# Linear attention: the split parts of q and k laid out in DRAM by segment and feature row

**Profile.** One profiled execution on the slowest core, in us unless ns is written; L12 is line 12 of the kernel. 1 busy time (PEld: TensorE's weight loads), 2 busy tenths in 40 slices (PEclk: granted clock), 3 DMA queues, 4 the chain that ended last, 5 costly groups with the idle time before them and its releaser, 6 DMA issues.

```text
span 1322.4 us, 21962 instructions
## 1 busy us (share of the span) xinstructions
PE 1191.1 (90%) x8248; PEld 559.7 (42%) x8248; DVE 718.5 (54%) x1421; ACT 907.4 (69%) x1315; POOL 443.5 (34%) x381
## 2 busy tenths in 40 slices
PE   5768989898799899979969999999999999989998
PEld 3435555555546466646621112222222222246665
DVE  2227777778669898778831122223322321277776
ACT  5204443333087787423349999999999999988984
POOL 3424665555045344475553000001000100045552
PEclk9888999999799999999979999999999999999999
DMA  9997999999110000004220101111111000000001
GB/s 266 143 129 128 150 159 149 143 138 137 19 48 1 1 1 0 1 32 132 76 66 25 41 25 33 33 35 46 33 33 33 25 25 25 1 1 17 33 33 48
DMA packets 74143, 81.52 MB, mean 62 GB/s; under 512 B 8240, under 2 KB 62256, under 8 KB 74032
## 3 DMA queue, kind: packets, MB, share of 16 engines
q1 hardware_dynamic: 74032, 80.06, 31.7%
HBM read 54.86 MB, written 25.17 MB: 61 GB/s over the span
## 4 chain that ended last, share of the span: by engine, by line
PE 19%; ACT 18%; issue 16%; POOL 4%; DVE 2%; ACTq 0%; POOLq 0%; DVEq 0%
ACT prob L1774 16%; PE psum L1276 4%; POOL prob L1537 4%; PE psum L1245 4%; PE psum L1755 3%; PE psum L1744 2%; PE psum L1716 2%; PE psum L1255 1%; DVE x L395 1%; PE psum L981 1%; PE psum L1263 0%; PE psum L1235 0%; ACT gate L1297 0%; PE psum L1454 0%; POOL k_stack L1542 0%
## 5 line engine op out<-in xcount | busy, mean ns | idle before, releaser
L1774 ACT ACTIVATE prob<-psum 128x1024 f32<-128x1024 f32 x512 | 472.2, 1229 | 4.0 <-PE psum L1744 1.3
L1755 PE MATMUL psum<-prob,v_all 128*32 128x512 f32 x2048 | 274.9, 608 | 0.0
L1744 PE MATMUL psum<-q_stack,k_stack 51*128 51x512 f16 x1024 | 188.1, 390 | 28.3 <-issue 5.2
L1744 PEld LDWEIGHTS psum<-q_stack,k_stack 51*128 51x128 f16 x1024 | 45.0, 93 | 299.4 <-ACT prob L1774 280.2
L1790 DVE STREAM_TRANSPOSE turned<-psum 128x512 f32<-128x512 f32 x32 | 22.9, 717 | 244.6 <-PE psum L1755 244.6
L961 PE MATMUL psum<-xT,w_first 128*128 128x512 f16 x512 | 121.4, 382 | 9.2 <-ACT gate L1002 4.9
L1171 POOL TENSOR_TENSOR total<-total,square_h 128x512 f32<-128x512 f32 x56 | 82.3, 1470 | 121.2 <-ACT square_h L1022 111.8
L548 PE MATMUL psum<-xT,w_qkvu 128*128 128x512 f32 x192 | 97.4, 636 | 9.2 <-DMA w_qkvu<-in_w_qkvu 9.2
L473 POOL TENSOR_TENSOR tq_diff<-tq_mag,tq_raw 128x512 f32<-128x512 bf16 x8 | 9.3, 1163 | 278.8 <-DVE tq_mag L460 278.8
L728 DVE TENSOR_TENSOR scored<-psum,decay 128x512 f32<-128x512 f32 x128 | 85.4, 680 | 30.4 <-PE psum L577 30.2
L1376 POOL TENSOR_TENSOR hidden<-gate 128x512 f32<-128x512 f32 x64 | 73.4, 1146 | 78.1 <-ACT gate L1297 71.8
(11 more groups left out here) (181 smaller groups left out, 2017.7 us busy)
## 6 DMA issues: line engine op xcount, KB each, us to landing
parts_dram<-parts SPq DMA_DIRECT2D x32, 384.0 KB, 3.7
q_stack<-parts_dram SPq DMA_DIRECT2D x96, 128.0 KB, 7.7
k_stack<-parts_dram SPq DMA_DIRECT2D x96, 128.0 KB, 8.5
parts_dram<-parts SPq DMA_DIRECT2D x32, 256.0 KB, 2.8
q_stack<-parts_dram SPq DMA_DIRECT2D x96, 64.0 KB, 2.1
k_stack<-parts_dram SPq DMA_DIRECT2D x96, 64.0 KB, 2.1
xT<-in_xT SPq DMA_DIRECT2D x8, 512.0 KB, 7.1
x<-in_x SPq DMA_DIRECT2D x4, 1024.0 KB, 10.9
```

Source lines behind the costliest of these rows:

```text
L1744: m = e.matmul(pairs[r][:, h * N:(h + 1) * N], A.k_stack[head_rows(h), s, pair, kb * P:(kb + 1) * P], A.q_stack[head_rows(h), s, pair, th ...
L1755: m = e.matmul(out_bank(n)[j * HP:(j + 1) * HP, :], v_all[:, b * TB + kb, unit * HU + j, :], A.prob[:, n % 3 * 2 + j // 2, j % 2 * N:(j % ...
L1774: e.activation(A.prob[:, buf, :], pairs[k % 3][:, :], ACT.Exp, scale=SCORE_SCALE).then_inc(signals["a_exp"], 1)
```

**Old kernel.**

- time, median of 3 runs (lowest, highest): 1324.22 us (1324.0, 1324.85)
- the profiled execution: its own time, its span: 1324.56 us, 1322.4 us
- busy over the span: PE, ACT, DVE, POOL: 90%, 69%, 54%, 34%
- linear attention (by the windows of the trace): up to about 353 us
- q_stack from parts_dram: 96 issues of 128 KB, median 7.7 us to landing
- k_stack from parts_dram: 96 issues of 128 KB, median 8.5 us to landing
- parts_dram from parts: 32 issues of 384 KB, median 3.7 us to landing
- mean time of one such issue on SyncE: 0.43 us (stacks), 0.37 us (parts)

**Computes.**

```python
qkvu = x @ W_qkvu.T
q, k, v, u = jnp.split(qkvu, 4, axis=-1)
q = _silu(to_heads(q)); k = _silu(to_heads(k)); v = to_heads(v)
...
    qkv_none_diag = jnp.einsum('bhmd,bhde->bhme', qi * q_decay, kv)
    qk = jnp.einsum('bhmd,bhsd->bhms', qi, ki) * diag_decay
    qkv_diag = jnp.einsum('bhms,bhse->bhme', qk, vi)
    kv_new = block_decay * kv + jnp.einsum('bhsd,bhse->bhde', ki * k_decay, vi)
...
o = o * jax.lax.rsqrt(jnp.mean(o * o, axis=-1, keepdims=True) + EPS)
return (u * o) @ W_out.T
```

**Modification.** The DRAM tensor of the parts is now indexed by segment, block, part, feature of the head, head and token. A block is written with three transfers, one for each part, where each of 128 rows of 512 tokens (1 KB) goes to its place. A stack's row, 8 heads of 512 tokens, is then one run of 8 KB in DRAM, and the read needs no rearrangement. What waits for a block's write counts three transfers.

```diff
-        part_d = [nc.dram_tensor("parts_dram0", [B, 2 * KB, PARTS, P, S], BF16, kind="Internal").ap(),
+        part_d = [nc.dram_tensor("parts_dram0", [SEGS, 2 * KB, PARTS, HD, HB, T], BF16, kind="Internal").ap(),
...
+        PART_OUT = 16 * PARTS
...
-                    act.wait_ge(f"lin_part{n % 3}", 16 * (n // 3))
+                    act.wait_ge(f"lin_part{n % 3}", PART_OUT * (n // 3))
...
-                    pool.wait_ge(f"lin_part{n % 3}", 16 * (n // 3))
+                    pool.wait_ge(f"lin_part{n % 3}", PART_OUT * (n // 3))
...
-                    b, t = divmod(s * T, S)
                     sp.wait_ge("qk_lo", n + 1)
-                    e.dma_start(part_d[0][b, blk, :, :, t:t + T].rearrange("c p t -> p c t"), L.parts[:, n % 3]).then_inc(signals[f"lin_part{n % 3}"], 16)
+                    for c in range(PARTS):
+                        e.dma_start(part_d[0][s, blk, c].rearrange("d h t -> h d t"), L.parts[:, n % 3, c, :]).then_inc(signals[f"lin_part{n % 3}"], 16)
...
-                        sp.wait_ge(f"lin_part{n % 3}", 16 * (n // 3 + 1))
+                        sp.wait_ge(f"lin_part{n % 3}", PART_OUT * (n // 3 + 1))
...
-                            src = part_d[0][b, blk, part, :, t:t + T].rearrange("(h d) t -> d h t", d=HD)
-                            e.dma_start(stack[r * HD:(r + 1) * HD, half], src).then_inc(signals[f"lin_stack{half}"], 16)
+                            e.dma_start(stack[r * HD:(r + 1) * HD, half], part_d[0][s, blk, part]).then_inc(signals[f"lin_stack{half}"], 16)
```

More of the change, by code:

```diff
@@ L871, in linear_over @@
             for i in range(3):
-                engine.wait_ge(f"lin_part{i}", 16 * (32 // 3 + (i < 32 % 3)))
+                engine.wait_ge(f"lin_part{i}", PART_OUT * (32 // 3 + (i < 32 % 3)))
             for half in range(KB):
```

**Effect.** The edit cost 0.51% of the run time.

| | before | after |
|---|---|---|
| time, median of 5 runs (lowest, highest) | 1324.36 us (1324.0, 1326.06) | 1331.24 us (1330.4, 1332.51) |
| span of the profiled execution | 1322.4 us | 1328.6 us |
| start of the first matmuls that sum the squares (L605, after L606) | 103.97 us | 109.12 us |
| start of the last score matmul | 353.0 us | 359.8 us |

The ratio is 1.0051, with a 95% interval of 1.0039 to 1.0062: the kernel became slower by half a per cent. The spans differ by 6.2 us. By the sum of squares, at 103.97 us before, the changed kernel is 5.2 us behind, and by the last score matmul, at the end of the linear attention, 6.8 us.

The account below looks back on a forecast made before the run. It took full DMA engines to bound the linear attention's two ends and TensorE its steady stretch; gains of 9, 7, 4 and 3 us made 23, about 21 after other waits, so 1303 us, 1290 to 1321 in 8 of 10 cases.

Parts of the forecast that it names:

- The steady stretch gains almost nothing: Middle of the linear attention: TensorE is nearly full, 37.14 of 40 us, so a faster DMA buys almost nothing.
- The waits at the beginning are made by the DMA: Start of the linear attention: TensorE's waits for k_stack, 14.1 us, and for ScalarE, 9.09 us, come from the full DMA.
- The waits for k_stack: TensorE in the linear attention: of 14.1 us waiting for k_stack, 9 us were counted as won.
- the one behind ScalarE: TensorE near 104 us: of 9.09 us waiting for square of ScalarE, 7 us were counted as won.
- the clock: TensorE's granted clock, which falls during the waits in the linear attention: 3 us were counted as won.
- Rows of 8 KB go at the rate of the opening loads: Stack reads: at the opening's 318 GB/s, a segment's stacks need about 10 us of DMA time instead of 20 to 25.
- The last stacks, 4 us: End of the linear attention, 330 to 340 us: TensorE waits behind the DMA after the last stacks' issue; 4 us won.
- The writes cost three issues for which SyncE has room: Writes of the parts: runs stay 1 KB, with 64 more issues of 0.37 us on SyncE, which has room.
- The way it gets slower: Three writes hold parts buffers 1 us longer in each of 32 blocks; ScalarE waits: about 1336 us; slower, chance 0.08.
- The other way named: Stack reads: sixteen rows of 8 KB spread badly over the engines: about 1336 us; slower in any way, chance 0.08.

**Why the prediction was wrong.**

The measured outcome, slower by 0.5%, has one main cause: the pattern in which the changed kernel writes each part to DRAM, 8 heads by 16 features by 512 tokens. While such writes are alone in the queue the DMA engines are half used (share 0.54, 192 GB/s), where the single write of before filled them (1.08, 380 GB/s). With the rows of 8 KB kept and each of the three writes laid down in one run instead, in the order of the partitions, the kernel took 1321.72 us against 1331.24 us for the change. (The rows read then mix heads and features, so the values are not those of the reference; the work is the same.) By the ratios to the kernel before that ran beside each, 0.9976 and 1.0051, the scattered pattern alone costs about 10 us. Three transfers as such cost next to nothing: with a single write the ratio is 0.9966. The gain that should have paid for this was small, because longer rows hardly sped up the stack reads, the transfers that bring the parts back as stacks.

The time per packet did not change. From the windows, 192 GB/s are 187.5 packets of 1 KB per us, and 16 engines at a share of 0.54 give 8.64 us of engine time per us, so 46 ns each; with the runs in order 376 GB/s at 1.08 come to 47 ns. Packets as quick as ever with half the engine time used is what one sees when half of the engines get none, or when packets are issued too slowly. It was not the issue: the last of these writes was issued by 24.2 us, and from 24.25 to 26 us the rate was still 192 GB/s at a share of 0.55. And the count of small packets points to half of the engines: each scattered write left 8 packets of 4 bytes, and the same write in order 16. The Trainium skill, "DMA: Bandwidth & Descriptors", section "Why a DMA increments its semaphore by 16 and not by 1", says that a transfer is spread over the largest number of engines up to 16 that divides the count of the outermost dimension on both sides; that would be 8 here. The trace agrees, with its share of 0.54 and 8 small packets for each write. The profile has only the mean of the 16 engines, so which ones stood idle is not seen.

Point by point:

**The steady stretch gains almost nothing: right.** There TensorE is busy 37.14 of 40 us. When the stack reads were made nearly twice as fast by other landing partitions, the DMA share went from 1.02 to 0.53 and TensorE was busy 35.97 of 40. From the first sum of squares behind a long wait, at 103.97 us before, to the last of the stage it took 251.4 us in both kernels.

**The waits at the beginning are made by the DMA: right, as another change showed.** With nothing but the landing partitions of the stacks moved, the kernel before took 1303.9 us against 1325.81 beside it. The waits of TensorE for k_stack, 5.92 and 8.15 us, became 1.00 and 2.74, the later one behind ScalarE 4.25 in place of 9.09, and the sum of squares began 21 us earlier. So some 21 us were there to be won, as forecast, but not by this change. That the total agrees is in part luck. The waits for k_stack gave 10.3 us where 9 were counted, the one behind ScalarE 4.8 where 7 were, and the wait near the last stacks, for which 4 were counted, only 0.8. For the rest of the 21 us, the clock among it, for which 3 were counted, no run gives a price.

**Rows of 8 KB go at the rate of the opening loads: wrong, and this is the step that took the gain away.** The forecast compared the 151 GB/s of the steady stretch with the 318 GB/s of the opening and put the difference down to the length of the run. But the opening's runs are not all of 2 KB and more, as it took them to be: in its 25 us, 5.2 of some 7.9 MB moved in packets of 1 KB, of 46 ns each. The two also differ in where they land: a stack read fills 16 neighbouring partitions, a load of x all 128. With rows of 8 KB the burst of stack reads moved from 109 to 121 GB/s; with rows of 1 KB sent to every sixth partition it moved from 109 to 205. So the landing partitions set the rate. With the rows of 8 KB and the single write kept, the kernel took 1321.38 us, 4.4 us less than the kernel before beside it, where 23 were counted. The trace before spoke against the forecast: from 22.5 to 24 us the writes with the same runs of 1 KB moved at 380 GB/s.

The Trainium skill, "SBUF — State Buffer", section "Door 1: The DMA port swizzle (why `[64,N]` ≈ `[32,N]`)", says that a transfer's rate goes by how many of the memory's 16 ports its partitions reach, and lists 104 GB/s for partitions 0 to 15, which reach four. The burst at 109 GB/s agrees. By the map that the Trainium skill gives there, as an estimate, sixteen rows at every sixth partition reach 13 or 14 ports, two rows at most on each; that they went at 205 GB/s agrees in kind.

**The last stacks, 4 us: put down to the wrong cause.** The wait of TensorE near 334 us was for DVE's scored, 5.36 us. In the kernel of before with only the stack rows moved to every sixth partition it is still 4.58 us, ending at 318 us, when the windows show the DMA idle from 310 us on (1 and 2 GB/s). So the stack reads account for no more than some 0.8 us of it.

**The writes cost three issues for which SyncE has room: mis-sized.** An issue took 0.57 us and not the 0.37 of before, so a block takes about 1.7 us of SyncE in place of 0.37. A second term was put at nothing: that the writes themselves move more slowly. The stack reads of the first segment wait until the writes have landed, and they started 2.8 us later, 28.20 in place of 25.36 us. Counted from the first write's issue that is 8.2 us, where it was 5.9 before and 6.2 with the three writes in order. With one write and two small transfers of the same scattered pattern put ahead of it, which carry none of the data, a block's issues took 1.6 us, nearly as long as in the change, and the stack reads began after 6.7 us. At this place, then, it is mostly the slower transfers and not the issues. Over the whole kernel those small transfers cost 0.42% (1325.24 us) over one write alone, so issue time may be a part of the 10 us; how the two share them was not settled.

**The way it gets slower: near.** Three small writes that hold the parts buffers 1 us longer in each of 32 blocks were named, with 1336 us. The wait of ScalarE for a buffer did grow, but only from 12.1 to 15.1 us in all, 2 us of it in one wait near 61 us, and the time was 1331.24. And not their number did it: with the same three in plain order the wait is 10.5 us and the time near that of one write, so that 1336 came near is in part luck. The other way named, sixteen rows of 8 KB that spread badly over the engines, was not seen: once they landed on every sixth partition they went at 202 GB/s, and rows of 1 KB at 205.

**What to carry to other kernels.**

A low rate at a full DMA share does not yet say that the packets are too short: compare with a transfer of the same run length in the same trace, and ask where the slow one lands. A layout that makes one side of a round trip through DRAM contiguous scatters the other, and the scattered side can lose what the other gains: here the same three writes went at 192 to 201 GB/s scattered, by the packet counts on half of the engines, and at 376 in order. Here the better remedy was to leave the DRAM layout alone and to spread the landing rows over the partitions, which the sum in the matmul allows, as q and k are permuted alike; that took 1303.9 us against 1325.81 for the kernel before beside it.

**What the runs showed that was not expected.**

The time to issue a transfer of 128 KB on SyncE went by its pattern: 0.43 us (128 rows in order), 0.57 us (8 by 16 by 512 scattered in DRAM), 0.42 us for a stack of 16 rows of 8 KB and 0.59 to 0.60 us once its rows stood on every sixth partition. With the spread rows 128 KB at every 0.60 us are 218 GB/s, near the 202 to 205 GB/s measured, so the issue is then about what sets the pace.

A packet takes longer where many land in few places. In the first burst of stack reads before, 109 GB/s are 106 packets of 1 KB per us, and a share of 1.17 of 16 engines is 18.7 us of engine time per us: 176 ns for a packet. With the same rows on every sixth partition, 205 GB/s at a share of 0.68 come to 54 ns, and for a packet of a write it was 46 ns. A full DMA share therefore need not mean that the engines move what they can.
